# The rows of B and of C of a state: one transfer into a buffer of two rows, or two transfers into two buffers

### Which function is being tuned?

```python
Bt = u @ WB.T                      # (8, 512, 16)
Ct = u @ WC.T                      # (8, 512, 16)
def step(h, inps):
    d_l, b_l, c_l, u_l = inps
    h = jnp.exp(d_l[..., None] * A) * h + (d_l * u_l)[..., None] * b_l[:, None, :]
    y_l = jnp.einsum('ben,bn->be', h, c_l)
    return (h, y_l)
...
x = x + 0.5 * ffn(layernorm(x), w_gate, w_up, w_down)      # gate, up, 2-of-4 selection, down
x = x + state_space(layernorm(x), ...)
x = x + 0.5 * ffn(layernorm(x), w_gate, w_up, w_down)
```

### What does the change do?

The two buffers of a group become one buffer of two rows in each partition, filled by one transfer with one semaphore, on which both GpSimd and VectorE wait. The scratch in DRAM keeps its size and gets one more dimension.

```diff
-        bc_dram = nc.dram_tensor("bc_dram", [2, 2 * N, L], f32).ap()
+        bc_dram = nc.dram_tensor("bc_dram", [2, 2, N, L], f32).ap()
...
-        Bb = [sb(f"Bb{k}", [P, L]) for k in range(ROWS)]
-        Cb = [sb(f"Cb{k}", [P, L]) for k in range(ROWS)]
+        rows = [sb(f"rows{k}", [P, 2, L]) for k in range(ROWS)]
...
-            *(f"b_loaded_{k}" for k in range(ROWS)), *(f"c_loaded_{k}" for k in range(ROWS)),
+            *(f"rows_loaded_{k}" for k in range(ROWS)),
...
-                        sp.dma_start(bc_dram[key[1] % 2], bcs).then_inc(sem["bc_stored"], 16)
+                        sp.dma_start(bc_dram[key[1] % 2].rearrange("k n l -> (k n) l"), bcs).then_inc(sem["bc_stored"], 16)
...
-                act.dma_start(Bb[m % ROWS][:], bc_dram[b % 2][n:n + 1, :].broadcast_to([P, L])).then_inc(sem[f"b_loaded_{m % ROWS}"], 16)
-                act.dma_start(Cb[m % ROWS][:], bc_dram[b % 2][N + n:N + n + 1, :].broadcast_to([P, L])).then_inc(sem[f"c_loaded_{m % ROWS}"], 16)
+                act.dma_start(rows[m % ROWS][:], bc_dram[b % 2][:, n, :].unsqueeze(0).broadcast_to([P, 2, L])).then_inc(sem[f"rows_loaded_{m % ROWS}"], 16)
...
-                    dve.wait_ge(sem[f"c_loaded_{m % ROWS}"], 16 * (m // ROWS + 1))
+                    dve.wait_ge(sem[f"rows_loaded_{m % ROWS}"], 16 * (m // ROWS + 1))
...
-                nc.vector.tensor_tensor(pr[u % RING][:], decay[u % BANKS][:], Cb[m % ROWS][:], ALU.mult).then_inc(sem["weighted_ready"], 1)
+                nc.vector.tensor_tensor(pr[u % RING][:], decay[u % BANKS][:], rows[m % ROWS][:, 1, :], ALU.mult).then_inc(sem["weighted_ready"], 1)
...
-                    pool.wait_ge(sem[f"b_loaded_{m % ROWS}"], 16 * (m // ROWS + 1))
+                    pool.wait_ge(sem[f"rows_loaded_{m % ROWS}"], 16 * (m // ROWS + 1))
...
-                nc.gpsimd.tensor_tensor(db[u % RING][:], du[:, e, :], Bb[m % ROWS][:], ALU.mult).then_inc(sem["input_ready"], 1)
+                nc.gpsimd.tensor_tensor(db[u % RING][:], du[:, e, :], rows[m % ROWS][:, 0, :], ALU.mult).then_inc(sem["input_ready"], 1)
```

### What did one profiled run look like?

The page is one execution under the profiler, slowest core; times in us unless marked ns, Lnnn a source line. Parts: engine busy times, 40 slices in busy tenths (PEclk is TensorE's granted clock), DMA queues, the critical chain, the costliest instruction groups (busy, mean ns, idle before and its releaser), DMA issues. The chain is left out here.

```text
span 3693.9 us, 39886 instructions
## 1 busy us (share of the span) xinstructions
PE 3414.6 (92%) x11888; PEld 2107.1 (57%) x11888; DVE 3031.5 (82%) x3560; ACT 2020.0 (55%) x2723; POOL 2591.9 (70%) x2069
## 2 busy tenths in 40 slices
PE   7999999999999999899999999888988999888889
PEld 5665566556655665556655565546545565455455
DVE  4445898788889889898988899988989998899823
ACT  4325656557565674557555675656555665554321
POOL 0005786776887778787787788878988978989700
PEclk9999999999999999999999999999999999999999
DMA  8656466756656566466565575546646566455333
GB/s 330 213 172 196 148 212 208 224 162 208 212 172 216 178 213 224 145 202 205 188 206 176 188 227 186 183 158 213 221 123 210 172 210 206 163 164 183 115 111 100
DMA packets 247573, 696.52 MB, mean 189 GB/s; under 512 B 27632, under 2 KB 27888, under 8 KB 237680
## 3 DMA queue, kind: packets, MB, share of 16 engines
q1 hardware_dynamic: 173632, 559.72, 44.1%
q10 hardware_dynamic: 73728, 134.25, 13.9%
HBM read 619.94 MB, written 76.55 MB: 189 GB/s over the span
## 5 line engine op out<-in xcount | busy, mean ns | idle before, releaser
L1200 POOL TENSOR_TENSOR db<-du,Bb 128x512 f32<-128x512 f32 x1024 | 1319.0, 1288 | 795.6 <-DVE decay L1080 469.1
L1211 POOL TENSOR_TENSOR y<-y,pr 128x512 f32<-128x512 f32 x1024 | 1347.5, 1316 | 105.1 <-DVE pr L1090 104.2
L1080 DVE TENSOR_TENSOR_SCAN decay<-decay,db 128x512 f32<-128x512 f32 x1024 | 1251.7, 1222 | 153.1 <-ACT decay L770 141.8
L770 ACT ACTIVATE decay<-delta,aneg 128x512 f32<-128x512 f32 x1024 | 698.3, 689 | 1007.7 <-DVE pr L1090 1004.5
L585 PE MATMUL main<-zhi,wunit 128*128 128x512 f32 x2048 | 925.0, 452 | 133.0 <-ACT h L795 93.4
L648 PE MATMUL side<-h,wdown 128*128 128x512 f32 x2048 | 926.9, 597 | 9.4 <-DVE res_r L1065 3.3
L587 PE MATMUL main<-zhi,wunit 128*128 128x512 f32 x2048 | 826.2, 403 | 0.0
L586 PE MATMUL main<-zlo,wunit 128*128 128x512 f32 x2048 | 825.4, 403 | 0.0
L1090 DVE TENSOR_TENSOR pr<-decay,Cb 128x512 f32<-128x512 f32 x1024 | 701.6, 685 | 27.9
L648 PEld LDWEIGHTS side<-h,wdown 128*128 128x128 f32 x2048 | 388.7, 191 | 433.5 <-issue 402.9
L585 PEld LDWEIGHTS main<-zhi,wunit 128*128 128x128 f32 x2048 | 394.9, 193 | 334.1 <-ACT h L795 132.7
(11 more groups left out here) (88 smaller groups left out, 2711.4 us busy)
## 6 DMA issues: line engine op xcount, KB each, us to landing
wunit<-hl_dram SPq DMA_DIRECT2D x480, 512.0 KB, 4.1
wdown<-down_w_dram SPq DMA_DIRECT2D x256, 256.0 KB, 3.0
wmam<-mam_dram SPq DMA_DIRECT2D x128, 512.0 KB, 4.1
Bb<-bc_dram ACTq DMA_DIRECT2D x256, 256.0 KB, 4.2
Cb<-bc_dram ACTq DMA_DIRECT2D x256, 256.0 KB, 5.1
hl_dram<-wunit SPq DMA_DIRECT2D x32, 512.0 KB, 2.9
skip_dram<-skb SPq DMA_DIRECT2D x64, 256.0 KB, 4.3
delta<-skip_dram SPq DMA_DIRECT2D x16, 1024.0 KB, 7.5
```

Of the source, the lines that this page charges most:

```text
L770: nc.scalar.activation(decay[u % BANKS][:], delta[:, e, :], ACT.Exp, scale=aneg[:, e, n:n + 1]).then_inc(sem["decay_ready"], 1)
L1080: nc.vector.tensor_tensor_scan(decay[u % BANKS][:], decay[u % BANKS][:], db[u % RING][:], 0.0, ALU.mult, ALU.add).then_inc(sem["state_read ...
L1200: nc.gpsimd.tensor_tensor(db[u % RING][:], du[:, e, :], Bb[m % ROWS][:], ALU.mult).then_inc(sem["input_ready"], 1)
L1211: nc.gpsimd.tensor_tensor(y[:, e, :], y[:, e, :], pr[u % RING][:], ALU.add).then_inc(sem["sum_ready"], 1)
```

### How long did it take before?

| what | value |
|---|---|
| time, median of 3 runs (range) | 3691.6 us (3690.63 to 3695.29) |
| profiled execution: its own time / its span | 3695.64 us / 3693.9 us |
| TensorE matmul busy | 3414.6 us (92%) |
| VectorE / GpSimd / ScalarE busy | 3031.5 (82%) / 2591.9 (70%) / 2020.0 us (55%) |
| granted TensorE clock, mean | 0.973 |
| DMA queue 1 / queue 10, share of 16 engines | 44.1% / 13.9% |
| issue to landing of a row, median: B / C, 256 KB each | 4.2 / 5.1 us |

### What happened to the run time?

The kernel became faster by about 6 us: less than 0.2%, but clear of the noise.

What follows compares the result with a forecast made beforehand. TensorE, busy 92% of the span, bounds the kernel, with VectorE's loop sharing the pace in scan stretches. Of about 13 us exposed, a third or less reaches the end: 4 us off 3691.82 us gives 3688 us, range 3675 to 3698.

Steps and rivals of the forecast that it cites:

- About 115 us of the queue come free: ScalarE's queue: 256 fewer row issues at about 0.45 us each, if a joint issue costs what one did.
- Bytes and packets stay the same: Row transfers: joining two into one leaves bytes and packets unchanged, and no engine's work on data changes.
- Little of that is on the path: ScalarE's decays wait 1004.5 us in all for VectorE, slack that swallows a shorter issue.
- Where the time would come back: Only where ScalarE is late: VectorE waits 141.8 us for decays, TensorE 93.4 us for gates, together 235 us.
- The size of the term: Issues ahead of such waits: one in six, 0.3 us each, about 13 us; a third or less reaches the end, taken as 4 us.
- The way to slower: GpSimd starts groups late as B's row is announced about 1.3 us later; about 3704 us if VectorE lost 0.05 us per group; unlikely.

### Why was the prediction right, and which step of it missed?

The forecast was 3688 us, a gain of 4 us; 3685.5 us was measured, a gain of 6.3 us (ratio 0.9983, 0.9977 to 0.9989, so 4.1 to 8.5 us). Point by point:

- **Main cause, as measured.** ScalarE issued two row transfers directly behind each other, 0.81 us in all, behind a decay of 0.69 us. Where its next instruction was ready, it waited for the queue: 15.8 us in 58 places. One joint issue takes 0.37 us, ends inside the decay, and leaves none of these waits. With the joint buffer kept and two issues put back, the time was that of before (ratio 1.0002, 0.9992 to 1.0012), with 18.2 us of such waits. With the old buffers and all 512 transfers, but the two issues placed behind two different decays, the gain was there (ratio 0.9974, 0.9965 to 0.9983), with 1.8 us of them. With four issues in a row the kernel took 3734.7 us and showed 142.3 us of them.
- **"About 115 us of the queue come free": held, by two misses that cancel.** The issues took 213.6 us before and 94.9 us after, 118.7 us less. The joint issue cost 366 ns, not the 326 ns of one row, but the issues before took 14.7 us more than 256 times their two medians.
- **"Bytes and packets stay the same": the packets did not.** On the queue of the rows the bytes stayed (134.25 and 134.23 MB), but the packets fell from 73,728 to 69,632, 16 for each transfer less. That is not what paid: with the two issues behind two decays there are 73,728 again, and the gain is there.
- **"Little of that is on the path": held.** The decay covers 0.69 of the 0.81 us of a pair, and only behind 57 of the 256 pairs does a wait put down to issue follow a decay. ScalarE's waits for VectorE still total about 1010 us.
- **Where the time would come back: borne out in the profiles.** The prediction looked for it in VectorE's waits for decays and TensorE's waits for gates, 235.2 us together. They fell by 7.1 us, to 135.7 and 92.4 us; with two issues into one buffer they stood at 235.3 us again, with the issues apart at 229.6 us, and with four issues they rose to 288.6 us. That is one profile of each, so the sizes are rough. The other 228 us stayed, as it judged. What it didn't read is the cause ahead of them: ScalarE's own waits marked issue, lines of 0.2 to 4.7 us each. Added up, they would have given the term that it had to guess.
- **The size of the term: too small at its last step.** One issue in six exposed, by 0.3 us, 13 us in all, was a guess that came near, in part by luck: 57 of 256 were, by 0.25 us each, and 1.6 us at the start make 15.8 us. It let a third or less of that reach the end; 6.3 of 15.8 us did, 0.40, which makes 6.3 us out of 4. The share is no constant: with four issues it was 0.35, and with the issues apart 9.6 us came of 14.0 us of waits less (0.69; 0.45 to 0.92 by the interval of the ratio).
- **The way to slower, B's row announced with C's: next to nothing.** The rows land 5.4 us after the issue, where B's landed after 4.2 us, but beyond the start GpSimd waited for rows once, for 0.5 us.

How a wait on ScalarE becomes time at the end is only partly shown. In the two profiles, four of the largest steps by which the scans of the kernel after get ahead, at about 780, 975, 3053 and 3101 us and about 6 of the 10.0 us together, lie behind a place where TensorE ran at the lower clock level before and not after. The last of them, by stretches, before (start:end, length, busy us of PE, PEld, DVE, ACT, POOL, then the granted clock, DMA share, GB/s):

```profile
3070.00:3089.00 19.00, 16.87 (x51) 9.20 (x49) 18.81 (x23) 7.09 (x11) 19.00 (x17) 1.00 0.82 273
3089.00:3095.00 6.00, 5.87 (x10) 2.60 (x11) 5.93 (x8) 1.80 (x3) 6.00 (x6) 0.72 0.79 311
```

and after:

```profile
3062.00:3081.00 19.00, 16.87 (x51) 9.21 (x49) 18.77 (x24) 6.73 (x11) 19.00 (x17) 1.00 0.79 280
3081.00:3087.00 6.00, 5.86 (x14) 2.77 (x15) 5.97 (x7) 2.17 (x4) 6.00 (x6) 1.00 0.77 296
```

The second stretch is at 0.72 of 2.4 GHz before, so partly at 1.2 GHz, and at 1.00 after; ahead of it TensorE was busy for the same 16.87 of 19 us. Eight matmuls there, timeline before and after:

```profile
3089.13 5.37 PE L694 MATMUL side<-du,wmam 128*128 128x512 f32 x8 [2.27 <-DMA du<-u_dram]
```
```profile
3081.14 3.67 PE L693 MATMUL side<-du,wmam 128*128 128x512 f32 x8 [2.27 <-DMA du<-u_dram]
```

They took 1.70 us more, behind the same wait of 2.27 us for a transfer. What made the clock fall in one run and not in the other is not shown. One more such fall, at 288 us and only before, comes before the first row is issued (at 314.6 us), so that one can't come from a wait for an issue of rows. Over the runs whose clock is on record the mean was 0.9745 for the kernel before, 0.9748 with two issues into one buffer, 0.9756 with the issues apart, 0.9760 after the change and 0.9705 with four issues. It goes along with the waits, but between the two kernels without such waits the one with the lower mean had the lower time. Nor is the clock all of it: among runs with a mean of 0.975, three with the issues apart took 3679.9 to 3684.7 us and twelve of the kernel before, measured beside them, 3686.3 to 3694.3 us. For the joint transfer six such runs, measured at another time, took 3684.5 to 3691.5 us; how much of its 6.3 us comes through the clock, and how much through instructions that simply start earlier, stays open.

### What carries over to other kernels?

In this kernel an issue of a transfer held up the engine that carries it where it outlasted the instruction it ran behind and the next one was ready. The rows of waits marked issue, added up, give the exposed time, once each is seen to stand behind an issue (those at the weight split, 21.6 us, do not); from a third to two thirds of it reached the end here. Issues behind one another add up: join them, or place each behind an instruction of its own that lasts longer than the issue, which here needed no new buffer. Don't cut a transfer by partitions if its issue is the cost: with halves the kernel took 3734.7 us.

### What was not expected of the hardware?

- The time of an issue hardly depends on its size: 326 ns for one row, 366 ns for two (256 and 512 KB landed). It depends on what was issued just before: 326 ns alone, 451 ns directly behind another one.
- Transfers of half the partitions were slower to issue, not faster: 452 ns at the head of a row of four and 617 ns (median) over all.
- The joint transfer landed both rows after 5.4 us (median), no later than the second of two separate ones (5.1 us after an issue that began about 0.36 us later).
